# Expert blocks: maxima and shift rows per half of the queries, spread over the whole section

### What does this kernel compute?

```python
x = x + attn_a(layernorm(x)); x = x + ffn(layernorm(x))
x = x + attn_b(layernorm(x)); x = x + ffn(layernorm(x))      # x: (4, 1024, 128)

# in ffn: B, S, D = 4, 1024, 128; N_HEADS, N_KV, NUM_REP, HEAD_DIM = 16, 4, 4, 8
k, v = repeat(k, NUM_REP, axis=1), repeat(v, NUM_REP, axis=1)
scores = einsum('bhqd,bhkd->bhqk', q, k) / sqrt(HEAD_DIM)
attn = softmax(scores, axis=-1)
out = einsum('bhqk,bhkd->bhqd', attn, v)
src = rmsnorm(x + out @ ow + ob, norm1_w)
return rmsnorm(src + moe(src, gate_w, w1, w2), norm2_w)
```

### What was edited?

The unit of the maxima and shift rows becomes one half of the queries of one group: 16 pairs instead of 32, so there are twice as many transposes, splits and loads of shift rows, each for half the queries, and the tiles mpart and m_tok get two copies. The plan gives slots a weight, less where a piece for VectorE stands beside, and spreads all pairs of the section over all but the last slots in proportion; a floor keeps each half's maxima ready ahead of its own first step. The first and the last section have more weight in the first 24 slots. The shift rows are taken in an even slot, after 3 or 4 slots. Eight instead of four transfers load one set of shift rows. The opening section makes both halves of the first group. REST, the empty steps after the heads pieces, becomes 5.

```diff
-        mpart = fsb("mpart", [P, REP * NT * 2])
-        m_tok = fsb("m_tok", [P, REP * NT])
-        sh = fsb("sh", [REP * NT, F_KV, 2, P], BF16)
+        mpart = fsb("mpart", [P, 2, REP * NT])
+        m_tok = fsb("m_tok", [P, 2, REP * NT // 2])
+        sh = fsb("sh", [REP * NT // 2, F_KV, 2, 2, P], BF16)
...
-        NM = REP * NT * 2
+        NM = REP * NT
...
-        REST = 4
+        REST = 5
...
-        def shift_tensor(pe, k):
+        def shift_tensor(pe, qh, k):
             pe.wait_ge(F["m"], k + 1)
-            pe.transpose(PS[0:REP * NT, 7, 0:P], m_tok[:, :], ident[:, :]).then_inc(F["mt"], 1)
...
-        def tokens_vector(dve, k):
+        def tokens_vector(dve, qh, k):
             dve.wait_ge(F["mxd"], (k + 1) * NM)
+            if k >= 2:
+                dve.wait_ge(F["mt"], k - 1)
+            dve.tensor_reduce(m_tok[:, qh, :], mpart[:, qh, :].rearrange("p (m k) -> p m k", k=2), AX,
+                              ALU.max).then_inc(F["m"], 1)
+
+        def shift_vector(dve, u, qh, k):
+            dve.wait_ge(F["mt"], k + 1)
+            dve.tensor_scalar(sh[:, u, qh, 0, :], PS[0:NM // 2, 7, 0:P], -1.0, None, ALU.mult).then_inc(F["hi2"], 1)
+            dve.wait_ge(F["hi2"], k + 1)
+            dve.scalar_tensor_tensor(sh[:, u, qh, 1, :], PS[0:NM // 2, 7, 0:P], -1.0, sh[:, u, qh, 0, :], ALU.mult,
+                                     ALU.subtract).then_inc(F["lo2"], 1)
+
+        def shift_sync(sp, u, qh, k):
+            sp.wait_ge(F["lo2"], k + 1)
             if k:
-                dve.wait_ge(F["mt"], k)
-            dve.tensor_reduce(m_tok[:, :], mpart[:, :].rearrange("p (m k) -> p m k", k=2), AX,
-                              ALU.max).then_inc(F["m"], 1)
-
...
-        def shift_sync(sp, u, k):
-            sp.wait_ge(F["lo2"], k + 1)
+                sp.wait_ge(F["shl"], 16 * SHIFT_LOADS * k)
             for i in range(2):
                 for r in range(2):
                     row = TILE * r + SHIFT + i
-                    sp.dma_start(q_op[row:row + 1, 2 * u:2 * u + 2, :].rearrange("o p (j n) -> o (p j) n", n=P),
-                                 sh[2 * NT * r:2 * NT * (r + 1), u, i, :]).then_inc(F["shl"], 16)
-
-        SHIFT_LOADS = 4
+                    for p in range(2):
+                        h = (2 * r + p) * 4
+                        sp.dma_start(q_op[row:row + 1, 2 * u + p, qh * HALF:(qh + 1) * HALF]
+                                     .rearrange("o (j n) -> o j n", n=P),
+                                     sh[h:h + 4, u, qh, i, :]).then_inc(F["shl"], 16)
+
+        SHIFT_LOADS = 8
 
         LATER = 3
 
-        def maxima_plan(more):
-
-            units = F_KV if more else F_KV - 1
-            plan, done, ahead = [[] for slot in range(2 * NS)], 0, 2 * (2 * NP * 4 // AHEAD // 2)
-            for slot in range(2 * NS):
-                due = slot * AHEAD // 4 + 1 if slot < ahead // 2 else NP + 1 + (slot - ahead // 2) * PACE // 4
-                while done < min(due, NP * units):
+        def halves(tail, more):
+
+            return [(u, qh) for u in range(1, F_KV) for qh in range(2)] + ([(0, 0), (0, 1)] if more else [])
+
+        YIELD = {"heads": 1, "moments": 2, "gate": 2}
+        FULL = 12
+
+        def maxima_plan(tail, more):
+
+            todo, beside = halves(tail, more), pieces_by_step(tail, more)
+            last = 2 * NS - LATER - 2
+            weight = []
+            for slot in range(last + 1):
+                piece = beside[slot // 2] if slot // 2 < len(beside) else None
+                extra = 3 if slot < 2 * NT + 8 and not (tail and more) else 0
+                weight.append(FULL + extra - (YIELD.get(piece[0], 0) if piece else 0))
+            total = NP * len(todo)
+            plan, done, sum_ = [[] for slot in range(2 * NS)], 0, 0
+            for slot in range(last + 1):
+                sum_ += weight[slot]
+                due = -(-total * sum_ // sum(weight))
+                for k, (u, qh) in enumerate(todo):
+                    if k < len(todo) - (2 if more else 0):
+                        wanted = 2 * (STEPS * u + NT * qh) - LATER - SLACK
+                        start = wanted - 2 * NT if k else 0
+                        if slot >= start:
+                            due = max(due, NP * k + min(NP, -(-NP * (slot + 1 - start) // (wanted - start))))
+                while done < min(due, total):
                     plan[slot].append(divmod(done, NP))
                     done += 1
                     if done % NP == 0:
                         plan[slot].append((done // NP - 1, "tokens"))
-                        plan[slot + LATER].append((done // NP - 1, "shift"))
-            assert done == NP * units
+                        plan[(slot + LATER + 1) // 2 * 2].append((done // NP - 1, "shift"))
+            assert done == total
             return plan
 
+        SLACK = 4
+
...
                             pe.wait_ge(ld[0], 16 * SLOT_LOADS)
-                        maxima_tensor(pe, (k + 1) % F_KV, k, n)
+                        maxima_tensor(pe, u, qh, k, n)
 
             for g in range(NS):
                 u, st = divmod(g, STEPS)
-                if st == 0 and u:
-                    pe.wait_ge(F["shl"], 16 * SHIFT_LOADS * u)
+                if st % NT == 0 and (u, st // NT) in todo[:2 * (F_KV - 1)]:
+                    pe.wait_ge(F["shl"], 16 * SHIFT_LOADS * (todo.index((u, st // NT)) + 1))
                 scores(g, 0)
                 maxima(2 * g)
                 piece = beside[g] if g < len(beside) else None
...
                 operands_sync(sp, u)
 
             operands_sync(sp, F_KV - 1)
-            shift_sync(sp, 1, 0)
...
+            done = []
+            shifts((1, 0), (1, 1))
             if not more:
-                shift_sync(sp, 2, 1)
-                shift_sync(sp, 3, 2)
+                shifts((2, 0), (2, 1), (3, 0), (3, 1))
...
-            shift_sync(sp, 2, 1)
+            shifts((2, 0), (2, 1))
...
+                for qh in range(2):
+                    shift_vector(dve, 0, qh, qh)
                 end_section(dve, "dve", first)
 
...
@@ -2138,16 +2180,19 @@
                         pe.wait_ge(weights_in, 16 * FIRST_LOADS)
                     piece_tensor(pe, piece, False, True, spare=True)
                 pe.wait_ge(ld[0], 16 * SLOT_LOADS)
-                for n in range(NP):
-                    maxima_tensor(pe, 0, 0, n)
-                shift_tensor(pe, 0)
+                for qh in range(2):
+                    for n in range(NP):
+                        maxima_tensor(pe, 0, qh, qh, n)
+                shift_tensor(pe, 0, 0)
+                pe.wait_ge(F["lo2"], 1)
+                shift_tensor(pe, 1, 1)
                 end_section(pe, "pe", first)
```

More of the change, by code:

```diff
@@ L1219, in program, with maxima_tensor @@
         MAX_AT = SCORE_BANKS
-        def maxima_tensor(pe, u, k, n):
-            p, qt, half = n // (2 * NT), n // 2 % NT, n % 2
+        def maxima_tensor(pe, u, qh, k, n):
+            p, qt, half = n // NT, 4 * qh + n // 2 % 4, n % 2
             i = k * NM + 2 * n
@@ L1230, in maxima_tensor @@
                           k_op[rows, u, half * HALF:(half + 1) * HALF], start=True, stop=True).then_inc(F["mx"], 1)
-        def shift_tensor(pe, k):
+        def shift_tensor(pe, qh, k):
             pe.wait_ge(F["m"], k + 1)
-            pe.transpose(PS[0:REP * NT, 7, 0:P], m_tok[:, :], ident[:, :]).then_inc(F["mt"], 1)
-        def maxima_vector(dve, k, n):
-            p, qt, half = n // (2 * NT), n // 2 % NT, n % 2
+            pe.transpose(PS[0:NM // 2, 7, 0:P], m_tok[:, qh, :], ident[:, :]).then_inc(F["mt"], 1)
@@ L1238, in maxima_vector @@
+        def maxima_vector(dve, qh, k, n):
+            p, half = n // NT, n % 2
             i = k * NM + 2 * n
             for r in range(2):
-                col = ((2 * r + p) * NT + qt) * 2 + half
+                col = ((2 * r + p) * 4 + n // 2 % 4) * 2 + half
                 dve.wait_ge(F["mx"], i + r + 1)
-                if n == 0 and k:
-                    dve.wait_ge(F["m"], k)
-                dve.tensor_reduce(mpart[:, col:col + 1], PS[:, MAX_AT + (i + r) % MAX_BANKS, :], AX,
+                if n == 0 and k >= 2:
+                    dve.wait_ge(F["m"], k - 1)
+                dve.tensor_reduce(mpart[:, qh, col:col + 1], PS[:, MAX_AT + (i + r) % MAX_BANKS, :], AX,
@@ L1245, in maxima_vector @@
                                   ALU.max).then_inc(F["mxd"], 1)
-        def tokens_vector(dve, k):
+        def tokens_vector(dve, qh, k):
             dve.wait_ge(F["mxd"], (k + 1) * NM)
-            if k:
-                dve.wait_ge(F["mt"], k)
-            dve.tensor_reduce(m_tok[:, :], mpart[:, :].rearrange("p (m k) -> p m k", k=2), AX,
-                              ALU.max).then_inc(F["m"], 1)
[L1254 to L1259, removed]
@@ L1283, in maxima_plan @@
                         plan[slot].append((done // NP - 1, "tokens"))
-                        plan[slot + LATER].append((done // NP - 1, "shift"))
-            assert done == NP * units
```

(61 more changed lines are left out.)

### Where does the old version spend its time?

One profiled execution on the slowest core, in us unless ns is written; L12 is line 12 of the kernel. 1 busy time (PEld: TensorE's weight loads), 2 busy tenths in 40 slices (PEclk: granted clock), 3 DMA queues, 4 the chain that ended last, 5 costly groups with the idle time before them and its releaser, 6 DMA issues.

```text
span 3881.5 us, 67273 instructions
## 1 busy us (share of the span) xinstructions
PE 3263.6 (84%) x23994; PEld 1877.7 (48%) x23994; DVE 2830.0 (73%) x8223; ACT 1917.3 (49%) x3607; POOL 975.6 (25%) x938
## 2 busy tenths in 40 slices
PE   4777777389898898987998989999579898898987
PEld 3666766122225334255676767767222225334255
DVE  4887878688885867724887878877689884876823
ACT  2332332078783765842333333333168784775852
POOL 3544444110110201000554545545110110200000
PEclk7777777599999999998999999999689999999998
DMA  2010110100000000000000000000100010000000
GB/s 63 1 33 1 33 33 1 57 24 20 2 30 8 14 18 7 2 1 34 1 1 1 1 1 1 1 1 1 58 24 14 8 30 8 9 22 7 2 1 22
DMA packets 65615, 58.07 MB, mean 15 GB/s; under 512 B 15040, under 2 KB 49152, under 8 KB 65280
## 3 DMA queue, kind: packets, MB, share of 16 engines
q1 hardware_dynamic: 65280, 53.78, 5.2%
HBM read 41.03 MB, written 12.19 MB: 14 GB/s over the span
## 4 chain that ended last, share of the span: by engine, by line
PE 60%; DVE 24%; issue 6%; ACT 5%; POOL 2%; SPq 1%; DMA 1%; PEldq 0%; DVEq 0%; another core or an unknown queue 0%; ACTq 0%; PEld 0%; POOLq 0%
DVE mpart L1244 11%; PE ps L1311 9%; PE ps L1728 6%; PE ps L1442 6%; PE ps L1700 6%; PE ps L1453 6%; PE ps L1299 5%; PE ps L1229 5%; PE ps L1714 3%; DVE work L689 3%; PE ps L1615 3%; ACT probs L1427 2%; DVE best L686 2%; PE ps L563 2%; PE ps L587 2%
## 5 line engine op out<-in xcount | busy, mean ns | idle before, releaser
L1244 DVE TENSOR_REDUCE mpart<-ps 128x1 f32<-128x512 f32 x2048 | 1256.3, 681 | 166.0 <-PE ps L1229 154.0
L1427 ACT ACTIVATE probs<-ps 128x512 f32<-128x512 f32 x2048 | 1112.6, 597 | 433.9 <-PE ps L1299 388.0
L1311 PE MATMUL ps<-probs,v_aug 128*32 128x256 f32 x8192 | 664.6, 397 | 22.7 <-ACT attT L1419 13.4
L1229 PE MATMUL ps<-k_op,q_op 62*128 62x512 bf16 x2048 | 422.3, 408 | 172.9 <-DVE mpart L1244 135.4
L1299 PE MATMUL ps<-q_op,k_op 64*128 64x512 bf16 x2048 | 409.9, 396 | 73.0 <-SPq L150 26.4
L1753 ACT ACTIVATE c_p<-ps,c_shift 128x128 f32<-128x128 f32 (+7 forms) x256 | 189.7, 741 | 562.6 <-DVE c_shift L1789 562.5
L1491 DVE SCALAR_TENSOR_TENSOR src<-ps,wt,src 128x128 f32<-128x128 f32 x512 | 144.2, 345 | 419.3 <-PE ps L1453 419.3
L1844 POOL TENSOR_TENSOR c_p<-c_p,c_rec 128x128 f32<-128x128 f32 (+7 forms) x256 | 293.2, 1146 | 236.1 <-DVE c_rec L1796 235.2
L1299 PEld LDWEIGHTS ps<-q_op,k_op 64*128 64x128 bf16 x2048 | 99.3, 93 | 507.1 <-ACT probs L1427 402.5
L1728 PEld LDWEIGHTS ps<-c_pT,c_v 128*128 128x128 f32 x2304 | 286.3, 192 | 55.5 <-issue 55.5
L1700 PE MATMUL ps<-qk 128*128 128x512 f32 (+3 forms) x768 | 294.7, 493 | 14.1 <-issue 10.0
(11 more groups left out here) (250 smaller groups left out, 4717.0 us busy)
## 6 DMA issues: line engine op xcount, KB each, us to landing
q_op<-q_dram SPq DMA_DIRECT2D x384, 32.0 KB
v_win<-v_dram SPq DMA_DIRECT2D x32, 320.0 KB, 7.2
q_dram<-q_part SPq DMA_DIRECT2D x24, 256.0 KB, 2.1
k_op<-k_dram SPq DMA_DIRECT2D x64, 48.0 KB
v_dram<-v_tok SPq DMA_DIRECT2D x4, 512.0 KB, 3.6
f_w<-in_L_ffn_w SPq DMA_DIRECT2D x2, 1024.0 KB
k_op<-k_dram SPq DMA_DIRECT2D x64, 32.0 KB
q_op<-sh SPq DMA_DIRECT2D x128, 4.0 KB, 1.7
```

Source lines behind the costliest of these rows:

```text
L1229: pe.matmul(PS[:, MAX_AT + (i + r) % MAX_BANKS, :], q_op[rows, 2 * u + p, qt * P:(qt + 1) * P], k_op[rows, u, half * HALF:(half + 1) * HAL ...
L1244: dve.tensor_reduce(mpart[:, col:col + 1], PS[:, MAX_AT + (i + r) % MAX_BANKS, :], AX, ALU.max).then_inc(F["mxd"], 1)
L1311: ins = pe.matmul(PS[32 * h:32 * h + 32, 6, cols], v_aug[:, kt, u, :], probs[:, g % 2, h, cols], start=(kt == 0 and part == 0), stop=(kt = ...
L1427: act.activation(probs[:, g % 2, h, :], PS[:, i % SCORE_BANKS, :], ACT.Exp, scale=scale).then_inc(F["p"], 1)
```

### What were the times without the change?

| what | value |
|---|---|
| time, median of 3 runs | 3885.95 us (3884.35 to 3886.99) |
| time of the profiled execution | 3883.26 us |
| its span in the profile | 3881.5 us |
| PE busy | 3263.6 us, 84% |
| VectorE (DVE) busy | 2830.0 us, 73% |
| ScalarE (ACT) busy | 1917.3 us, 49% |
| reduces L1244 | x2048, 1256.3 us busy, 681 ns each |
| exponentials L1427 | x2048, 1112.6 us busy, 597 ns each |
| maxima matmuls L1229 | x2048, 422.3 us busy |
| score matmuls L1299 | x2048, 409.9 us busy |
| chain that ended last | PE 60%, DVE 24%, ACT 5%; of lines, L1244 11% is the largest |

### What was predicted before the run?

VectorE and TensorE were taken as nearly full in the dense stretch. Savings of 16 us (middle) and 16 us (last), less 4 us (first) and 4 us (openings), give 24 off 3886, taken as 22: 3864 us, 8 in 10 between 3844 and 3884.

### Faster or slower?

New time over old: 1.0067, so slower.

The changed kernel takes 3907.44 us (median of 5 runs, 3903.43 to 3917.74) against 3884.35 us before; by all runs together it takes 1.0067 times as long, 95% interval 1.0049 to 1.0085. It is slower by about 23 us, where 3864 us was forecast. The two profiled executions have spans of 3881.5 and 3905.6 us, so the traces show the same difference, 24.1 us.

The account below looks back on a forecast made before the run.

Parts of the forecast that it names:

- The opening sections: Opening sections: second transpose, two more small VectorE operations and eight row transfers per half, about 2 us lost each, 4 us.
- The last sections: Each block's last section: later deadline for half the queries moves some eight steps into the idle stretch, 8 us saved each.
- The middle sections: Four middle attention sections: spreading maxima saves about 6 us, less 2 us for four more shift rows, 4 us net each.
- The piece that was priced: Middle sections' heads steps: two take about 5.8 us instead of 6.96, so eight save 4.8 us.
- The first sections: First sections: dense start kept, four more shifts, last shift nearer the section's end, 2 us lost each, 4 us.
- The prediction's strongest rival: Attention sections: all 32 added shifts stall VectorE, about 3934 us unhidden, 3894 us half hidden; chance of slower 0.11.

### Why was the prediction wrong?

**The main cause.** The change loads the shift rows of each half by themselves and cuts each load into eight transfers, so the rows of one group take sixteen transfers of 1 KB instead of four of 4 KB. SyncE's queue took about 0.6 us to issue one at either size, and the next use of the rows waits for the last of them. With half of the transfers left out everywhere (of the two bf16 rows of a shift, high and low, the low one not loaded) the same plan took 3869.77 us instead of 3907.44, below the 3884.8 us of the kernel before in the same comparison. So this half of the transfers costs about 38 us, and the change without it is worth about 15. Against the forecast the openings came out 11 us longer, the last sections 26 and the first three sections of both blocks 11.

**The opening sections, priced at 2 us each.** The prediction counted a second transpose, two small VectorE operations and the eight transfers per half, and gave them one lump of 2 us. The tail of the first opening grew from 5.64 to 13.44 us, 7.8 us. The term was mis-sized because the lump has no room for the issues: sixteen of about 0.61 us stand in a row instead of four, and twelve more are 7.4 us by themselves. The kernel before showed this price, four issues in 2.48 us. The second half's load also waits some 1 us for the first one's landing; the transposes and VectorE's work mostly run beside the queue. With eight fewer transfers in the openings alone the tail fell by 4.92 us and the kernel took 3896.26 us.

**The last sections, forecast as 8 us faster each.** The mechanism was right (the maxima do fill the idle stretch) and a step was left out. The prediction moved maxima into steps that had none and asked only whether the engines had room; it didn't ask when the rows made from those maxima would arrive. The later deadline leaves some two steps between the split of the shift and its use, and from the first of eight issues to the last landing it is 5.9 us. TensorE stood still for the rows eight times, 17.9 us in both blocks, and the last sections came out 10 us longer instead of 16 shorter. With the deadline four slots (two steps) earlier those waits were gone, the last sections were 17.9 us shorter in the trace and the kernel took 3895.85 us. With half of the transfers they came out 14.9 us shorter than before the change, close to the 16 us of the forecast. The Trainium skill, "DMA: Bandwidth & Descriptors", section "Rules for kernel authors", advises to issue a transfer early and wait on its semaphore late, and to join small transfers into large ones. The traces agree with both: 17.9 us of waits went with the earlier deadline, and 16 KB of rows held the queue 2.48 us as four transfers and 2 times 4.9 us as sixteen.

**The middle sections, forecast as 4 us faster each.** The piece that was priced came true: a heads step takes 2.88 us, and the steps with heads pieces (work of the previous batch) no longer alternate with 4.08 us. But the first three sections of both blocks together changed by 0.6 us where 12 us were forecast (16 from four middle sections less 4 lost in two first ones). The step that failed is that moved maxima would cost nothing where they land. In each of the four middle sections steps 8 to 15 (between two copies of attT, each the end of eight steps) fell from 28.3 to 25.0 us, but the 48 steps behind them grew, by 3.0, 6.7, 7.6 and 6.7 us. The row transfers are not the cause there, as these 48 steps take 142.8 to 143.9 us with half of the transfers and 142.7 to 144.2 with all. Whether the second shift per group or the fuller steps took the gain back was not separated.

**The first sections, forecast as 2 us slower each.** The prediction saw that their last shift comes nearer to the section's end. Its rows delay the next section: TensorE waits 4.28 and 4.25 us at the start of the second sections, 1.49 and 1.52 us before, and with half of the transfers 1.85 and 1.80. So this loss was seen, at 2.8 us instead of 2, and it is again the queue.

**The way to the slower side.** The prediction's strongest rival was that 32 more shifts stall VectorE while it waits for the transpose, at about 54 us of waiting if all did so. That wait did grow on single shifts, to 2.79 us at the end of a section where it had been 1.70, but in all it went from 18.6 to 32.5 us, and the kernel with half of the transfers, which is faster than the one before, has all these shifts and 30.4 us of that wait. So the kernel came out slower, as this rival had it, but by another link of the same chain: the queue that loads the rows. That the 3894 to 3934 us of this rival enclose the measured time is luck.

### What carries over to other kernels?

When a unit of work is halved, count the transfers on the path from its result to its next use, and price each at its measured issue time; here four pieces of 1 KB cost the queue as much as four of 4 KB. A deadline may be moved later only by what is left after that chain: here 0.5 us for the split, 4.3 us for seven issues, and 1.6 us from the eighth issue to its landing. An engine that becomes free is room for work, but the products of that work must still be on time.

### What had not been expected

One issue of a row transfer took 0.57 to 0.66 us at 1 KB, and four of 4 KB took 2.48 us before, also some 0.6 us each: the issue did not get shorter when the transfer did. The Trainium skill, "DMA: Bandwidth & Descriptors", section "Issuing engines are not separate DMA queues", says that the time a sequencer needs to initiate a transfer is usually small relative to the transfer. Here one issue takes 0.57 us and a single transfer 1.60 us from its issue to its landing. For eight in a row the measurement decides: the seven issues ahead of the last transfer were 4.3 of 5.9 us, three quarters of the wait.

A standstill of TensorE can also be paid afterwards. Windows of the kernel after around one wait in the last section:

```profile
1588.00:1593.00 5.00, 4.82 (x49) 1.39 (x47) 4.97 (x11) 4.07 (x9) 0.00 (x0) 1.00 0.01 1
1593.00:1595.00 2.00, 0.16 (x4) 0.00 (x0) 0.93 (x2) 0.40 (x1) 0.00 (x0) 1.00 0.05 10
1595.00:1599.00 4.00, 3.87 (x28) 0.79 (x28) 2.58 (x4) 2.98 (x6) 0.00 (x0) 0.70 0.00 0
```

The granted clock is 1.00 before the wait and 0.70 in the 4 us behind it, a mean of the two levels of 2.4 and 1.2 GHz. Behind the other three waits of this section it is 1.00 (1618 to 1622 us), 0.62 (1640 to 1644 us) and 0.50 (1662 to 1667 us). In the timeline of TensorE eight value matmuls that take 0.64 us ahead of the wait take 1.08 us behind it:

```profile
1592.52 0.64 PE L1339 MATMUL ps<-probs,v_aug 128*32 128x256 f32 x8
...
1597.05 1.08 PE L1339 MATMUL ps<-probs,v_aug 128*32 128x256 f32 x8
```

With half of the transfers and the waits nearly gone, the granted clock over 1590 to 1650 us was 1.00; over 1630 to 1670 us of the changed kernel it was 0.87. That run's waits are 17.1 us shorter in all and its last sections 25.0 us, so the waits seem to cost more than their own length. With the earlier deadline both fell by 17.9 us, but that edit also moves maxima, so what a standstill costs afterwards was not singled out.
